# Normalised rows of tiles 2 and 3 of batch 0 turned by DMA as fp16 pairs, and the freed PSUM banks used as a third pair of accumulators

## Chip, cores, metric

One core of a Trainium2 chip runs the whole program. The metric is device time in microseconds for one launch, smaller is better. TensorE (PE, with its weight loads, PEld), VectorE (DVE), ScalarE (ACT), GpSimd (POOL) and SyncE (SP, which issues the DMAs) each run their own list of instructions in order, and wait for each other by semaphores.

## The reference, cut to what matters

```
q1 = fake_quant(layernorm(x)); q2 = fake_quant(ctx)          # 8 bits, scale and zero point
x  = x + tanh(g_xattn) * (q1 @ q2)                           # x: 2 x 512 x 1024, ctx: 2 x 1024 x 1024
h  = layernorm(x)
routing = softmax(mean(h[:, 179:511]) @ router_W.T + router_b)   # 8 experts, rank 16
base = h @ W.T + b                                           # W: 1024 x 1024, f32
lora = einsum(h @ A, B, routing) * 2
x  = x + tanh(g_ffn) * (base + lora)
```

## The kernel before

The 1024 rows of x are eight tiles `t` of 128 rows, 0 to 3 of batch 0 and 4 to 7 of batch 1. K is the 1024 columns as 8 blocks of 128, and `n` is one half (512 columns) of an output row. Each engine's list is written out by hand, an order of calls such as `low_rows(4)`, and that order differs from engine to engine.

Attention. SP loads context blocks `c` (0 to 7 batch 0, 8 to 15 batch 1). ACT makes them 8-bit (`quantise_ctx`, L554), and DVE, POOL or ACT subtracts 128 into fp16 `ctx_q` (`centre_ctx`, L758, L470, L563). A tile of x gets mean and variance on DVE (`ln1_stats`, L713), a power on POOL (`ln1_rsqrt`, L460), 8-bit rows on DVE (`quantise_x`, L753), and fp16 rows on ACT (`centre_x`, L543). Tiles 0 to 3 are turned by TensorE into the two PSUM banks `tr` (`transpose_xq`), tiles 4 to 7 by a DMA (`transpose_rows`). PE multiplies (`attend_step`, `attend_half`, L1179: four matmuls a call) and sums the context's columns (`column_sum_step`; for batch 1 DVE sums them first, `sum_ctx`, L767). DVE adds both to x (`attention_out` L799, which counts `x1_done`; `correct_x` L789).

Second layernorm and f32 matmul. f32 operands are kept as a high part and a low part (what is left), and every product is three matmuls: hi_hi, hi_lo, lo_hi. Loads of W, A and B come in 12 pieces. ACT makes the high part of each in order (`piece_high`, L568), and POOL the low part (`piece_low`, L483). Pieces 0 to 3 are columns n = 0 of W, 4 to 7 are n = 1, 8 and 9 are A, and 10 and 11 are B.

In batch 0 each tile goes through TensorE: ACT writes normalised f32 rows (`normalised`, L574), PE turns four blocks a call into a bank of `tr` (`transpose_xhat`, L1215), ACT copies out the high part (`xt_high`, L581), DVE the low part (`xt_low`, L869) and sums of the columns for the router (`query_part`, L862). In batch 1 each tile goes through DMA: ACT writes the rows as fp16 (`high_rows`, L594), DVE writes them in f32 (`ln2_norm`, L824) and the remainder as fp16 (`low_rows`, L834), SP turns both with DMAs in the memory of the context loads, `raw` (`transpose_high` L329, `transpose_low` L337), and ACT and DVE copy them back (`high_back` L600, `low_back` L839). DVE sums both (`query_high`, L847, `query_low`, L855).

PE's base product (`base_term`, L1246, four matmuls a call; `base`, L1220 to L1222, twelve a call) and `lora_up` share one accumulator pair of a tile, and DVE's `final` (L921) frees it. Both attention and base use `acc[t % 2]`, two pairs of banks. `router(b)` needs `query(b)`, hence the sums of all of a batch's tiles; `lora_down(b)` needs the turned rows of all four. POOL adds the bias to x (`add_bias`, L490) once ACT has added the row constant (`add_row_constant`, L606).

SP has one list, too. A transfer that must wait holds up all behind it. Its loads of context 8 to 15 go to four slots of `raw`, and the normalised pairs and the 8-bit rows lie in the same slots: `xhat_rows(t)` takes slots 0 and 1 for an even tile, and 2 and 3 for an odd one.

## Time and profile before

| | us |
|---|---|
| median of three runs | 168.04 (167.78 to 168.17) |
| the profiled execution | 167.92 |
| its span, first to last instruction | 166.0 |
| PE busy | 155.0 |
| DVE busy | 115.5 |
| ACT busy | 78.3 |
| POOL busy | 58.9 |

The span is what the trace covers. The 1.92 us between it and the execution's time lie around it. A matmul's duration in the trace (about 390 ns) is longer than the distance to the next one's start, as they are pipelined, so costs on PE are read from one start to the next.

### The profile page before, as it was taken

The page shows a single profiled execution, that of the slowest core. Times are in us where ns is not written, and L with a number is a line of the kernel's source. Part 1 is how long each engine was busy: PE and PEld are TensorE (multiplying, and loading weights), DVE is VectorE, ACT ScalarE, POOL GpSimd, SP SyncE. Part 2 cuts the span into 40 slices and gives each one's busy share as a digit, 9 for nine tenths or more (in the row PEclk, how much of TensorE's full clock was granted, in tenths as well). Part 3 has the DMA queues.
Part 4 walks back from the last instruction along what each step waited for, and adds up shares of the span by engine and source line. Part 5 has one row for each costly group of instructions (what it writes and reads, how often), then busy time and mean ns, then how long its engine had stood idle before and what let it go on. Part 6 is the DMA issues. An engine that isn't in the chain of part 4 may idle for free.

```text
span 166.0 us, 2243 instructions
## 1 busy us (share of the span) xinstructions
PE 155.0 (93%) x744; PEld 111.6 (67%) x744; DVE 115.5 (70%) x221; ACT 78.3 (47%) x93; POOL 58.9 (35%) x51
## 2 busy tenths in 40 slices
PE   0959999799999999999999999999999999999992
PEld 0324455388888878888776844678887788888880
DVE  0899789699977938998987989989785353011112
ACT  3099998798976899956110520222572300000000
POOL 3136437969990706950060201101019920000000
PEclk9999999999999999999999999999999999999999
DMA  3999999999873000116960090074540005010131
GB/s 99 386 419 414 396 393 392 338 362 405 325 252 136 0 0 0 67 63 188 194 172 18 21 226 11 0 167 85 99 94 2 0 0 192 4 63 0 69 120 63
DMA packets 23581, 25.87 MB, mean 156 GB/s; under 512 B 14738, under 2 KB 16018, under 8 KB 23570
## 3 DMA queue, kind: packets, MB, share of 16 engines
q1 hardware_dynamic: 23426, 25.73, 48.1%
q8 instruction: 6, 0.10, 0.3%
q14 instruction: 5, 0.04, 0.1%
q10 hardware_dynamic: 144, 0.00, 0.0%
HBM read 18.39 MB, written 4.19 MB: 136 GB/s over the span
## 4 chain that ended last, share of the span: by engine, by line
PE 79%; DMA 12%; SPq 4%; ACT 2%; DVE 1%; issue 1%; DVEq 0%
PE acc L1246 20%; PE acc L1220 13%; PE acc L1221 13%; PE acc L1222 13%; PE acc L1179 9%; DMA w_land<-ctx 7%; DMA w_land<-w_t 5%; SPq L347 2%; PE t_ps L1220 2%; PE tr L1215 2%; PE t_ps L1222 2%; PE t_ps L1221 2%; SPq L312 1%; ACT early_u L554 1%; ACT w_hi L568 1%; PE misc L1280 1%
## 5 line engine op out<-in xcount | busy, mean ns | idle before, releaser
L1220 PE MATMUL acc<-w_hi,xt_hi 128*128 128x512 f32 x80 | 31.7, 396 | 0.0
L1222 PE MATMUL acc<-w_hi,xt_lo 128*128 128x512 f32 x80 | 31.2, 390 | 0.0
L1221 PE MATMUL acc<-w_lo,xt_hi 128*128 128x512 f32 x80 | 31.2, 389 | 0.0
L921 DVE SCALAR_TENSOR_TENSOR x_sb<-acc,th,x_sb 128x512 f32<-128x512 f32 x15 | 11.0, 746 | 21.6 <-PE acc L1222 21.6
L490 POOL TENSOR_TENSOR x_sb<-x_sb,gbias 128x1024 f32<-128x1024 f32 x8 | 19.8, 2487 | 16.7 <-ACT x_sb L606 11.6
L1179 PE MATMUL acc<-ctx_q,xq_t 128*128 128x512 f16 x96 | 22.2, 380 | 0.0
L713 DVE BATCH_NORM_STATS2 stats<-x_sb 128x6 f32<-128x512 f32 x32 | 21.9, 686 | 0.5 <-DMA x_sb<-x 0.4
L483 POOL TENSOR_TENSOR w_lo<-w_land,w_hi 128x1024 fp32r<-128x1024 f32 x8 | 19.0, 2388 | 3.2 <-ACT w_hi L568 3.2
L1220 PEld LDWEIGHTS acc<-w_hi,xt_hi 128*128 128x128 f32 x80 | 15.0, 188 | 3.4
L1222 PEld LDWEIGHTS acc<-w_hi,xt_lo 128*128 128x128 f32 x80 | 15.0, 188 | 3.2
L1221 PEld LDWEIGHTS acc<-w_lo,xt_hi 128*128 128x128 f32 x80 | 15.0, 188 | 3.0
L543 ACT ACTIVATE raw<-xq_u,mid_neg 128x1024 f16<-128x1024 uint8 (+1 forms) x9 | 9.4, 1045 | 15.8 <-issue 15.8
L1179 PEld LDWEIGHTS acc<-ctx_q,xq_t 128*128 128x128 f16 x96 | 8.9, 97 | 11.1 <-issue 1.5
L465 POOL TENSOR_TENSOR rstd<-var_eps,neg_half 128x1 f32<-128x1 f32 x8 | 4.9, 617 | 27.7 <-DVE var_eps L810 27.6
L799 DVE SCALAR_TENSOR_TENSOR x_sb<-acc,gain,x_sb 128x512 f32<-128x512 f32 x16 | 11.9, 746 | 2.9 <-PE acc L1179 2.7
L1246 PE MATMUL acc<-w_hi,xt_hi 128*128 128x512 f32 x48 | 13.3, 406 | 0.0
L1246 PE MATMUL acc<-w_hi,xt_lo 128*128 128x512 f32 x48 | 12.8, 398 | 0.0
L1246 PE MATMUL acc<-w_lo,xt_hi 128*128 128x512 f32 x48 | 12.6, 394 | 0.0
L460 POOL TENSOR_TENSOR rstd<-var_eps,neg_half 128x1 f32<-128x1 f32 x8 | 5.7, 718 | 18.2 <-DVE var_eps L730 18.1
L554 ACT ACTIVATE early_u<-w_land,par,inv_s 128x1024 uint8<-128x1024 f32 x8 | 9.8, 1236 | 4.4 <-DMA w_land<-ctx 4.3
L600 ACT ACTIVATE xt_hi<-raw 128x1024 fp32r<-128x1024 f16 x4 | 4.2, 1060 | 12.7 <-DMA raw<-raw 6.4
L554 ACT ACTIVATE ctx_u<-raw,par,inv_s 128x1024 uint8<-128x1024 f32 x8 | 9.8, 1231 | 0.8 <-DMA raw<-ctx 0.7
(101 smaller groups left out, 266.3 us busy)
## 6 DMA issues: line engine op xcount, KB each, us to landing
w_land<-ctx SPq DMA_DIRECT2D x8, 512.0 KB, 8.9
w_land<-w_t SPq DMA_DIRECT2D x8, 512.0 KB, 6.8
raw<-ctx SPq DMA_DIRECT2D x8, 512.0 KB, 4.8
out<-x_sb SPq DMA_DIRECT2D x15, 256.0 KB, 2.1
x_sb<-x SPq DMA_DIRECT2D x7, 512.0 KB, 7.1
x_sb<-x SPq DMA_DIRECT2D x2, 256.0 KB, 3.8
b_land<-b_t SPq DMA_DIRECT2D x2, 256.0 KB, 7.7
a_land<-a_t SPq DMA_DIRECT2D x2, 256.0 KB, 7.5
```

The costliest lines, as they stand in the source:

```text
L483: nc.gpsimd.tensor_tensor(pieces[i][2], piece_raw(i), pieces[i][1].bitcast(F32), ALU.subtract).then_inc(w_lo_done, 1)
L490: nc.gpsimd.tensor_tensor(x_sb[:, t % XS, :], x_sb[:, t % XS, :], gbias[:, :], ALU.add).then_inc(xb_ready, 1)
L543: nc.scalar.activation(xq_rows(t)[:, cols], xq_u8[:, cols], ACT.Identity, bias=mid_neg[:, :], accum_out=total).then_inc(xq_rows_ready, parts)
L554: nc.scalar.activation(ctx_8bit(c), ctx_raw(c), ACT.Identity, bias=par[:, Z2:Z2 + 1], scale=inv_s[:, 1:2]).then_inc(ctx_u8_ready, 1)
L713: return nc.vector.bn_stats(stats[:, i, h, :], x_sb[:, t % XS, h * 512:(h + 1) * 512])
L799: nc.vector.scalar_tensor_tensor(out=sl, in0=attend_acc(t)[n][:, :], scalar=gain[:, 0:1], in1=sl, op0=ALU.mult, op1=ALU.add).then_inc(x1_d ...
L921: nc.vector.scalar_tensor_tensor(out=sl, in0=base_acc(t)[n][:, :], scalar=th[:, 1:2], in1=sl, op0=ALU.mult, op1=ALU.add).then_inc(final_do ...
L1179: mm = nc.tensor.matmul(attend_acc(t)[n][:, :], xq_t[:, t % TB, k, :], ctx_q[:, k, n * 512:(n + 1) * 512], start=(k == 0), stop=(k == K - 1))
L1220: nc.tensor.matmul(dst, lhs_hi, rhs_hi, start=first, stop=False)
L1221: nc.tensor.matmul(dst, lhs_hi, rhs_lo, start=False, stop=False)
L1222: return nc.tensor.matmul(dst, lhs_lo, rhs_hi, start=False, stop=last)
L1246: nc.tensor.matmul(base_acc(t)[n][:, :], lhs[:, t % TB, k, :], rhs[:, k, n * 512:(n + 1) * 512], start=(term == "hi_hi" and k == 0), stop= ...
```

## The change

Tiles 2 and 3 of batch 0 take the road that the tiles of batch 1 have: `high_rows`, `ln2_norm`, `low_rows`, two DMA transposes, `high_back`, `low_back`, `query_high` and `query_low` take the place of `normalised`, `transpose_xhat`, `xt_high`, `xt_low` and `query_part`. The constant XD = 2 is the first tile that does. The banks `tr` are then free after tile 1, and `banks` is a list of three pairs. Since `raw` now holds the pairs of tiles 2 and 3 first, the loads of context 8 to 11 wait until these are used. The order of the calls is written anew on all five engines: context 0 and 1 are loaded before tile 1 of x, the router's weights and the bias sooner, W's pieces 6 and 7 last, and the context of batch 1 after the transposes. Before `lora_down(0)`, PE has 33 calls of `base_term` (nine of them on tile 2) where it had 21.

```diff
+        XD = 2
...
+        banks = acc + [tr]
         def attend_acc(t):
-            return acc[t % 2]
+            return banks[(0, 1, 0, 1, 1, 2, 0, 1)[t]]
         def base_acc(t):
-            return acc[t % 2]
+            return banks[(0, 1, 2, 0, 2, 0, 1, 2)[t]]
...
             def load_ctx(c):
-                if K <= c < K + 4:
-                    wait_centred(sp, K - 1)
-                if K + 2 <= c < K + 4:
-                    wait_rows_taken(sp, 2 * (c - K) - 4)
-                    wait_rows_taken(sp, 2 * (c - K) - 3)
+                if c in (K, K + 2):
+                    sp.wait_ge(xh_in[2 + (c - K) // 2], 16)
+                    sp.wait_ge(xl_in[2 + (c - K) // 2], 16)
+                elif c in (K + 1, K + 3):
+                    t = 2 + (c - K) // 2
+                    sp.wait_ge(xt_hi_ready, NH * (t + 1))
+                    sp.wait_ge(xt_lo_ready, NH * (t + 1))
+                    sp.wait_ge(q_high, query_tiles(t))
+                    sp.wait_ge(q_low, query_tiles(t))
                 if c >= K + 4:
                     sp.wait_ge(ctx_u8_ready, c - 3)
                 sp.dma_start(ctx_raw(c), ctx[c // K, (c % K) * P:(c % K + 1) * P, :]).then_inc(ctx_in[c % K], 16)
...
+            load_ctx(0)
+            load_ctx(1)
             load_x(1)
-            load_ctx(0)
+            load_ctx(2)
             load_x(2)
-            load_ctx(1)
-            load_ctx(2)
-            load_ctx(4)
             load_ctx(3)
             load_x(3)
+            load_ctx(4)
             load_ctx(5)
             load_ctx(6)
+            load_router()
             load_ctx(7)
-            load_piece(5)
             load_piece(0)
+            load_piece(8)
+            load_piece(4)
             load_piece(1)
             load_piece(2)
+            load_bias()
+            load_piece(3)
+            load_piece(5)
+            load_piece(9)
+            load_x(4)
+            load_piece(11)
+            load_x(6)
+            load_piece(10)
+            load_piece(6)
+            load_piece(7)
+            transpose_high(2)
+            load_x(5)
+            transpose_low(2)
+            transpose_high(3)
+            transpose_low(3)
             load_ctx(8)
-            load_piece(3)
-            load_piece(4)
-            load_x(6)
-            load_router()
-            load_piece(7)
-            load_piece(6)
-            load_piece(11)
-            load_piece(8)
-            load_piece(10)
-            load_x(4)
-            load_piece(9)
             load_ctx(9)
+            load_ctx(10)
+            load_ctx(11)
             load_ctx(12)
-            load_ctx(10)
-            load_x(5)
             load_ctx(13)
-            load_ctx(11)
-            load_bias()
             load_ctx(14)
             load_ctx(15)
             store(0, 0)
             store(0, 1)
+            transpose_rows(4)
             load_x(7)
             store(1, 0)
-            transpose_rows(4)
             transpose_rows(5)
             store(1, 1)
             transpose_rows(6)
+            transpose_rows(7)
             store(2, 0)
             store(2, 1)
-            transpose_rows(7)
             transpose_high(4)
+            transpose_low(4)
             store(3, 0)
-            transpose_low(4)
+            transpose_low(5)
             transpose_high(5)
+            transpose_high(6)
             store(3, 1)
-            transpose_low(5)
-            transpose_high(6)
             transpose_low(6)
...
+            ln1_rsqrt(4)
+            ln1_rsqrt(5)
             piece_low(11)
...
+                if t < TB:
+                    wait_centred(act, K - 1)
+                    for i in range(TB):
+                        wait_rows_taken(act, i)
+                if t >= XD + 2:
+                    act.wait_ge(xh_in[t - 2], 16)
+                if t == TB:
                     act.wait_ge(ctx_u8_ready, 2 * K - 2)
-                else:
+                elif t == TB + 1:
...
@@ -641,7 +662,6 @@
             centre_x(3)
             piece_high(1)
             piece_high(2)
-            quantise_ctx(8)
             piece_high(3)
             piece_high(4)
             normalised(0, 0)
@@ -651,45 +671,42 @@
             xt_high(0, 1)
             piece_high(6)
             piece_high(7)
+            normalised(1, 0)
+            xt_high(1, 0)
+            normalised(1, 1)
+            high_rows(2)
+            xt_high(1, 1)
+            high_back(2)
+            scaled_bias()
+            high_rows(3)
+            add_row_constant(0)
             piece_high(8)
-            centre_ctx(8)
-            normalised(1, 0)
-            normalised(1, 1)
-            quantise_ctx(9)
-            xt_high(1, 0)
-            xt_high(1, 1)
-            centre_ctx(9)
-            normalised(2, 0)
-            normalised(2, 1)
-            quantise_ctx(10)
-            xt_high(2, 0)
             piece_high(9)
-            quantise_ctx(11)
-            xt_high(2, 1)
-            normalised(3, 0)
-            normalised(3, 1)
-            xt_high(3, 0)
             piece_high(10)
-            xt_high(3, 1)
-            piece_high(11)
-            centre_ctx(10)
-            quantise_ctx(12)
-            add_row_constant(0)
-            router_exp(0)
-            centre_ctx(11)
-            scaled_bias()
-            centre_ctx(12)
-            quantise_ctx(13)
-            centre_ctx(13)
+            high_back(3)
             add_row_constant(1)
             add_row_constant(2)
+            quantise_ctx(8)
+            centre_ctx(8)
...
+            router_exp(0)
+            quantise_ctx(10)
+            centre_ctx(10)
+            quantise_ctx(11)
+            centre_ctx(11)
+            quantise_ctx(12)
+            quantise_ctx(13)
+            centre_ctx(12)
             quantise_ctx(14)
+            centre_x(4)
+            centre_ctx(13)
             centre_ctx(14)
-            add_row_constant(3)
             quantise_ctx(15)
-            centre_x(4)
             centre_ctx(15)
             centre_x(5)
+            add_row_constant(3)
...
-                    terms = q_part[:, :, :]
+                dve.wait_ge(q_high, query_tiles(TB * (b + 1) - 1))
+                dve.wait_ge(q_low, query_tiles(TB * (b + 1) - 1))
+                first = 0
+                if b == 0 and XD == 2:
+                    dve.wait_ge(q_parts, parts_until(1, NH - 1))
+                    first = 1
+                terms = q_part[:, first:2 * len(q_tiles), :]
                 nc.vector.reduce_sum(q_sum[:, :], terms.rearrange("p j k -> p k j"), AX_X).then_inc(q_ready, 1)
...
+            correct_x(2, 0)
             xt_low(0, 0)
-            ln2_stats(1, 0)
-            ln2_stats(1, 1)
-            attention_out(2, 1)
+            correct_x(2, 1)
             xt_low(0, 1)
-            correct_x(2, 0)
             ln2_coef(1)
...
             attention_out(3, 0)
+            correct_x(3, 1)
             ln2_stats(2, 1)
-            correct_x(3, 1)
+            row_constant(0)
             attention_out(3, 1)
             ln2_coef(2)
             ln2_stats(3, 0)
             xt_low(1, 0)
             query_part(1, 0)
+            row_constant(1)
+            ln2_norm(2)
             xt_low(1, 1)
             query_part(1, 1)
             ln2_stats(3, 1)
-            xt_low(2, 0)
+            low_rows(2)
             ln1_stats(4, 0)
-            query_part(2, 0)
             ln2_coef(3)
-            xt_low(2, 1)
-            query_part(2, 1)
+            ln2_norm(3)
+            row_constant(2)
+            low_rows(3)
+            low_back(2)
+            query_high(2)
+            query_low(2)
+            query_high(3)
+            low_back(3)
+            query_low(3)
+            query(0)
             ln1_stats(4, 1)
...
             base_term(0, 0, "hi_hi", 0)
-            base_term(0, 0, "lo_hi", 0)
             base_term(0, 0, "hi_lo", 0)
             base_term(0, 0, "hi_hi", 1)
+            base_term(0, 1, "hi_hi", 0)
             base_term(0, 0, "hi_lo", 1)
-            base_term(0, 1, "hi_hi", 0)
+            base_term(0, 0, "lo_hi", 0)
             base_term(0, 1, "hi_hi", 1)
+            transpose_xhat(1, 0)
             base_term(0, 0, "lo_hi", 1)
-            transpose_xhat(1, 0)
-            transpose_xhat(1, 1)
             base_term(0, 1, "lo_hi", 1)
             base_term(1, 0, "hi_hi", 0)
             base_term(1, 0, "hi_lo", 0)
+            transpose_xhat(1, 1)
             base_term(1, 1, "hi_hi", 0)
+            base_term(0, 1, "lo_hi", 0)
+            base_term(0, 1, "hi_lo", 0)
+            base_term(1, 1, "lo_hi", 0)
+            base_term(1, 0, "hi_hi", 1)
             base_term(1, 1, "hi_hi", 1)
-            transpose_xhat(2, 0)
-            base_term(1, 0, "hi_hi", 1)
+            base_term(1, 1, "lo_hi", 1)
+            base_term(1, 1, "hi_lo", 1)
+            base_term(2, 0, "hi_hi", 0)
+            base_term(2, 1, "hi_hi", 0)
+            base_term(0, 1, "hi_lo", 1)
             base_term(1, 0, "hi_lo", 1)
-            transpose_xhat(2, 1)
-            base_term(1, 1, "lo_hi", 1)
+            base_term(2, 0, "hi_hi", 1)
+            base_term(2, 1, "hi_lo", 0)
+            base_term(2, 0, "hi_lo", 0)
+            base_term(1, 0, "lo_hi", 1)
             base_term(1, 1, "hi_lo", 0)
-            base_term(0, 1, "hi_lo", 1)
-            transpose_xhat(3, 0)
-            base_term(1, 1, "hi_lo", 1)
-            transpose_xhat(3, 1)
-            base_term(0, 1, "hi_lo", 0)
-            base_term(0, 1, "lo_hi", 0)
+            base_term(2, 1, "hi_hi", 1)
+            base_term(1, 0, "lo_hi", 0)
+            base_term(2, 0, "lo_hi", 1)
+            base_term(2, 0, "hi_lo", 1)
+            base_term(2, 1, "hi_lo", 1)
+            router(0)
             lora_down(0, 0, halfk)
```

## Rows read from the trace of the kernel before

**Rows 1.** The page: busy time of the engines, share of the span, instructions.
```profile
PE 155.0 (93%) x744; PEld 111.6 (67%) x744; DVE 115.5 (70%) x221; ACT 78.3 (47%) x93; POOL 58.9 (35%) x51
```
**Rows 2.** Busy time by stretch: PE, PEld, DVE, ACT, POOL, granted clock, DMA share, GB/s.
```profile
33.90:55.60 21.70, 21.70 (x109) 18.03 (x108) 18.93 (x40) 18.62 (x26) 15.76 (x12) 1.00 0.75 272
55.60:162.70 107.10, 107.08 (x499) 81.25 (x497) 69.53 (x124) 34.82 (x39) 25.88 (x17) 1.00 0.29 72
```
**Rows 3.** Timeline of PE: start, duration, line, operation, count, and the idle time before.
```profile
31.96 0.66 PE L1215 MATMUL tr<-ident,xhat 128*128 128x128 f32 x4 [1.04 <-ACT xhat L574]
...
33.67 1.17 PE L1246 MATMUL acc<-w_hi,xt_hi 128*128 128x512 f32 x4
...
44.68 1.98 PE L1246 MATMUL acc<-w_hi,xt_hi 128*128 128x512 f32 x8
46.50 0.60 PE L1215 MATMUL tr<-ident,xhat 128*128 128x128 f32 x4
46.86 1.17 PE L1246 MATMUL acc<-w_hi,xt_hi 128*128 128x512 f32 x4
47.87 1.08 PE L1246 MATMUL acc<-w_lo,xt_hi 128*128 128x512 f32 x4
```
**Rows 4.** Timeline of ACT before that wait, and the DVE step that it needs.
```profile
29.64 0.21 DVE L815 TENSOR_SCALAR ln_bias<-rstd,mv 128x1 f32<-128x1 f32 x1
...
30.15 1.06 ACT L568 ACTIVATE w_hi<-w_land 128x1024 fp32r<-128x1024 f32 x1 [1.51 <-DMA w_land<-w_t]
```
**Rows 5.** Timeline: tile 4 on the road by DMA (ACT, DVE, SP), and one reduction.
```profile
93.95 1.24 ACT L594 ACTIVATE raw<-x_sb,ln_bias,rstd 128x1024 f16<-128x1024 f32 x1
95.15 0.80 DVE L824 TENSOR_SCALAR xhat<-x_sb,mv,rstd 128x1024 f32<-128x1024 f32 x1
95.22 1.26 SPq L329 DMA_TRANSPOSE raw<-raw  x1
95.98 1.23 DVE L834 TENSOR_TENSOR raw<-xhat,raw 128x1024 f16<-128x1024 f32 x1
98.39 1.06 ACT L600 ACTIVATE xt_hi<-raw 128x1024 fp32r<-128x1024 f16 x1 [3.20 <-DMA raw<-raw]
...
103.55 0.68 DVE L839 CAST xt_lo<-raw 128x1024 fp32r<-128x1024 f16 x1
...
121.52 1.21 DVE L855 TENSOR_REDUCE q_part<-raw 128x8 f32<-128x1024 f16 x1
```
**Rows 6.** Timeline of DVE and POOL at 66 us, and the same DVE step later.
```profile
66.53 5.21 POOL L490 TENSOR_TENSOR x_sb<-x_sb,gbias 128x1024 f32<-128x1024 f32 x2 [1.49 <-ACT x_sb L606]
...
66.69 2.78 DVE L767 TENSOR_TENSOR ctx_colsum<-ctx_q 128x1024 f16<-128x1024 f16 x1
...
75.04 0.68 DVE L767 TENSOR_TENSOR ctx_colsum<-ctx_colsum,ctx_q 128x1024 f16<-128x1024 f16 x1
```
**Rows 7.** Timeline: statistics of tiles 2 and 3 ready (DVE), POOL's low parts between.
```profile
41.88 4.77 POOL L483 TENSOR_TENSOR w_lo<-w_land,w_hi 128x1024 fp32r<-128x1024 f32 x2
...
42.86 0.20 DVE L815 TENSOR_SCALAR ln_bias<-rstd,mv 128x1 f32<-128x1 f32 x1
...
49.57 0.20 DVE L815 TENSOR_SCALAR ln_bias<-rstd,mv 128x1 f32<-128x1 f32 x1
```
**Rows 8.** DMA: GB/s in 40 slices of 4.15 us, and issues with KB each and us to landing.
```profile
GB/s 99 386 419 414 396 393 392 338 362 405 325 252 136 0 0 0 67 63 188 194 172 18 21 226 11 0 167 85 99 94 2 0 0 192 4 63 0 69 120 63
...
raw<-ctx SPq DMA_DIRECT2D x8, 512.0 KB, 4.8
...
raw<-raw SPq DMA_TRANSPOSE x8, 3.1
```
**Rows 9.** Costliest groups on ACT of context 8 to 15: busy us, mean ns.
```profile
L554 ACT ACTIVATE ctx_u<-raw,par,inv_s 128x1024 uint8<-128x1024 f32 x8 | 9.8, 1231 | 0.8 <-DMA raw<-ctx 0.7
L563 ACT ACTIVATE ctx_q<-ctx_u,mid_neg 128x1024 f16<-128x1024 uint8 x8 | 9.1, 1140 | 0.1
```
**Rows 10.** Timeline of PE: batch 1's first attention half.
```profile
82.54 1.03 PE L1179 MATMUL acc<-ctx_q,xq_t 128*128 128x512 f16 x4
```

More of the change, by code:

```diff
@@ L178, in gated_block @@
         xl_ready = sem("xl_ready")
-        xh_in = [sem(f"xh_in{t}") for t in range(TB)]
-        xl_in = [sem(f"xl_in{t}") for t in range(TB)]
+        xh_in = [sem(f"xh_in{t}") for t in range(T)]
+        xl_in = [sem(f"xl_in{t}") for t in range(T)]
         q_high = sem("q_high")
@@ L850, in query_low @@
                 i = q_tiles.index(t % TB)
[L851 to L852 removed]
+                dve.wait_ge(xl_in[t], 16)
+                if t >= TB and i == 0:
                     dve.wait_ge(q_ready, 1)
@@ L1063, in _ @@
             correct_x(5, 0)
-            row_constant(5)
-            correct_x(5, 1)
-            attention_out(4, 1)
-            ln1_coef(7)
-            ln2_stats(4, 1)
-            quantise_x(7)
-            correct_x(6, 0)
-            correct_x(6, 1)
-            ln2_coef(4)
-            final(3, 0)
-            correct_x(7, 0)
-            ln2_norm(4)
-            low_rows(4)
-            final(3, 1)
-            correct_x(7, 1)
-            attention_out(5, 0)
+            ln1_coef(7)
@@ L1080, in _ @@
+            quantise_x(7)
+            attention_out(4, 1)
+            ln2_stats(4, 1)
+            final(2, 1)
+            correct_x(5, 1)
+            final(3, 0)
+            ln2_coef(4)
+            ln2_norm(4)
+            final(3, 1)
+            attention_out(5, 0)
+            low_rows(4)
+            attention_out(5, 1)
+            correct_x(6, 0)
             ln2_stats(5, 0)
-            attention_out(5, 1)
             ln2_stats(5, 1)
             attention_out(6, 0)
+            correct_x(6, 1)
@@ L1084, in _ @@
+            ln2_coef(5)
             low_back(4)
             ln2_norm(5)
+            low_rows(5)
+            attention_out(6, 1)
+            correct_x(7, 0)
+            attention_out(7, 0)
             ln2_stats(6, 0)
-            attention_out(6, 1)
-            ln2_coef(5)
             ln2_stats(6, 1)
-            attention_out(7, 0)
             ln2_coef(6)
+            low_back(5)
+            ln2_norm(6)
+            correct_x(7, 1)
+            attention_out(7, 1)
+            low_rows(6)
@@ L1092, in _ @@
             ln2_stats(7, 0)
-            low_rows(5)
-            attention_out(7, 1)
-            ln2_norm(6)
             ln2_stats(7, 1)
-            query_high(5)
-            low_back(5)
-            row_constant(6)
-            low_rows(6)
+            row_constant(4)
             ln2_coef(7)
             query_low(5)
+            row_constant(5)
             ln2_norm(7)
@@ L1406, in _ @@
             attend_half(6, 1, 0)
-            attend_half(6, 1, 1)
             attend_half(7, 0, 1)
-            base_term(4, 0, "hi_hi", 0)
             attend_half(7, 1, 0)
             base_term(4, 1, "hi_hi", 0)
-            base_term(4, 0, "lo_hi", 0)
+            base_term(4, 0, "hi_hi", 0)
+            base_term(4, 0, "hi_hi", 1)
+            base_term(4, 1, "hi_lo", 0)
+            attend_half(6, 1, 1)
             base_term(4, 1, "hi_hi", 1)
             attend_half(7, 1, 1)
-            base_term(4, 0, "hi_hi", 1)
+            base_term(4, 1, "lo_hi", 1)
+            base_term(4, 0, "hi_lo", 1)
+            base_term(4, 0, "lo_hi", 0)
             base_term(4, 0, "lo_hi", 1)
-            base_term(4, 1, "lo_hi", 1)
             base_term(4, 1, "hi_lo", 1)
+            base_term(4, 1, "lo_hi", 0)
+            base(5, 1, 0, halfk)
+            base(5, 0, 0, halfk)
+            base(5, 1, halfk, K)
             base_term(4, 0, "hi_lo", 0)
-            base_term(4, 0, "hi_lo", 1)
-            base(5, 1, 0, halfk)
-            base_term(4, 1, "hi_lo", 0)
-            base_term(4, 1, "lo_hi", 0)
-            base(5, 0, 0, halfk)
             base(5, 0, halfk, K)
+            base(6, 0, 0, halfk)
+            base(6, 0, halfk, K)
+            base(6, 1, 0, halfk)
+            router(1)
             lora_down(1, 0, halfk)
-            router(1)
             lora_down(1, halfk, K)
             route_column(1)
-            base(5, 1, halfk, K)
+            base(6, 1, halfk, K)
             lora_up(4, 0)
@@ L1433, in _ @@
             lora_up(5, 0)
-            base(6, 0, 0, halfk)
-            base(6, 1, 0, halfk)
-            base(6, 0, halfk, K)
             lora_up(5, 1)
+            lora_up(6, 0)
+            lora_up(6, 1)
             base(7, 0, 0, halfk)
+            base(7, 1, 0, halfk)
             base(7, 0, halfk, K)
-            lora_up(6, 0)
-            base(6, 1, halfk, K)
-            lora_up(6, 1)
-            base(7, 1, 0, halfk)
             lora_up(7, 0)
```

212 lines of the change are left out of this document (100 added, 112 removed).

## The prediction

> **What bounds the kernel now.** First the page's busy times: PE has 155.0 of the 166.0 us, DVE 115.5, the others far less [rows 1]. Then the table of stretches shows where PE is full: 21.70 of 21.70 us from 33.9, and 107.08 of 107.10 us to its last matmul at 162.7, all at granted clock 1.00 [rows 2]. So from 33.9 us on there is no wait to win back. The end moves if PE gets less work, if it begins that stretch sooner, or if a new wait appears. Ahead of the stretch, the timeline of PE shows one large wait: 1.04 us at the first `transpose_xhat`, at 31.96, for ACT's normalised rows [rows 3]. ACT came late because it had waited 1.51 us for piece 4 of W and cast it until 31.2; DVE's coefficient was there at 29.85 [rows 4].
>
> **What PE loses.** In the middle of the full stretch, eight matmuls of `base_term` take 46.50 − 44.68 = 1.82 us, so a call of four takes 0.91. The four transposes of half a tile and the four matmuls behind them take 47.87 − 46.50 = 1.37, so the transposes cost 0.46 [rows 3]. Tiles 2 and 3 have four such groups: 4 × 0.46 = 1.84 us less. All other matmuls stay; they are only moved.
>
> **The start.** Contexts 0 and 1 now load ahead of x tile 1, so ACT casts both first. Tile 1's statistics and fp16 rows are later, but PE has other calls ahead of them. I walked the new lists of DVE, ACT and POOL with the old durations. The last context block of batch 0 still arrives twelfth half megabyte in the queue, so PE finishes tile 0's attention within some tenths of before. Piece 4 is now loaded before pieces 1 to 3, and context 8 (a load and 1.23 us of ACT [rows 9]) has left this place. ACT can normalise at about 30.4, and PE, not ACT, then sets the first transpose, at about 31.2 instead of 31.96: 0.7 us won. Bounds: 1.04 won (the whole wait [rows 3]), and 0.5 lost if the small router load, moved ahead of context 7, holds it up.
>
> **Piece 7.** It moves to the end of the loads: 25 half megabytes (13.1 MB) are in front of or in it. The first nine slices of the old run moved 3199 GB/s × 4.15 us = 13.3 MB by 37.35 us [rows 8], so it lands near 36.9. ACT casts it in 1.06 [rows 4]: 38.0, and then writes `normalised(1, 0)` by 38.8. PE starts the base products at 33.67 − 0.7 = 33.0 [rows 3], has six calls before the one that needs piece 7 (33.0 + 5.5 = 38.5), and a seventh before the transposes of tile 1 (39.4). Slack 0.5, so I charge 0, and 1.5 us if the queue is 2 us late.
>
> **The pairs on the new road.** The first product of tile 2 is PE's twentieth call with two transposes before it: 33.0 + 19 × 0.91 + 0.9 = 51.2. Tile 2's coefficient is there at 42.86 or sooner [rows 7]. `high_rows` 1.24, from the DMA's issue to `high_back` 3.17, the copy 1.06 [rows 5]: 48.5. Slack 2.7. PE then has calls of tiles 0 and 1 as cover until 33 calls and two transposes are done: 33.0 + 30.0 + 0.9 = 63.9, where it needs `query(0)` for the router, and then all of xt for `lora_down`.
>
> Tile 3 is the late one. DVE now has instructions that POOL can shut out. Behind an `add_bias` of POOL, `sum_ctx` took 2.78 us, without one 0.68 [rows 6]. In batch 0 this road adds six that read two tensors of SBUF or run as fast as the casts (`ln2_norm` 0.80, `low_rows` 1.23, `low_back` 0.68 [rows 5], two of each), while POOL makes low parts of 2.39 each [rows 7]. In my walk `ln2_norm(2)` waits 1.3 for such a part and `low_back(3)` 1.5. That makes coefficient 3 about 50.5 (49.57 before [rows 7]), `high_rows(3)` 51.8, `low_rows(3)` 53.0, its transpose back at 53.1 + 3.2 = 56.3. On DVE, `low_back(2)` and three reductions of 1.21 [rows 5] last until 57.4, then the wait, `low_back(3)`, one more reduction: `query(0)` at about 61.0. PE needs it at 63.9. Slack 2.9, cost 0; without this cover each us of lateness costs one.
>
> The Trainium skill ("SBUF — State Buffer", section "Who interferes with whom") says that DVE in a 2-port mode, or with two SBUF inputs against a GpSimd instruction that reads SBUF, shares one port pair with GpSimd, and that the later one fully blocks. The 2.78 us against 0.68 agree.
>
> **What waits on SP.** The transposes wait for DVE and ACT, and behind them in SP's list stand x tile 5 and contexts 8 to 15. Tile 5 is first read after `query(0)`: no cost. Context 8 goes out at about 54.4 and lands 4.8 later [rows 8], at 59.2, where before its cast was at 26. ACT then has eight casts of 1.23 and eight of 1.14 [rows 9], with the softmax's exponential (PE's router at 64.4, so about 65.4) and `centre_x(4)` between: four are done before the exponential, and 65.9 + 6 × 2.37 + 1.15 = 81.3. PE's work from the router (lora_down 24 matmuls, 3 calls, five `lora_up`, two halves of `base(3, 0)` and one `lora_up`, at 0.91 per four) brings batch 1's attention to 82.7 (82.54 before [rows 10]), and the last four contexts are used at 83.6. Slack 2.3, cost 0. More base work lies in front of it than before, so less follows.
>
> The third pair of accumulators takes away waits that [rows 2] shows as none: 0 won. In batch 1, my walk has tile 5's low part back at 112 for a product at 114, and `query(1)` at 128 for a router at 134. Cost 0. The last `final` and stores are the same.
>
> **Sum.** 166.0 − 1.84 − 0.7 = 163.5 us of span. With the 1.92 around it 165.4; the profiled execution lies 0.12 under the median of 168.04, so 165.5.
>
> **Rivals.**
> 1. Piece 7 late. For: its last place, with 0.5 slack, and slices of 338 and 362 GB/s just before [rows 8]. Against: nothing is queued behind it. 2 us late gives 165.5 + 1.5 = 167.0.
> 2. The gain is used up by a wait of 2.5 us in batch 1's order, from 82 to 125 us: 168.0. For: DVE had few gaps there. Against: the walk finds none over its slack.
> 3. DVE shut out (slower). If all six instructions wait a whole POOL part, that is 14.3 us, of which 2.8 are in the walk. Already three more, 7.2, bring `query(0)` to 68.2; PE stands 4.3 us at the router: 169.8. It decides from 2.9 + 2.5 = 5.4 us of lateness. Against: POOL waits for pieces and powers and has gaps.
> 4. Context late (slower): ACT's contexts beyond 2.3 + 2.5 = 4.8 us late, 6 us say, give 169.2. For: all eight now start 30 us later. Against: the memory queue is empty by then [rows 8].
> 5. Transposes slower than in batch 1 (slower). At twice 3.17 us, the two of tile 3 that follow each other come back 6.3 late: a wait of 3.4, 168.9. Against: the same tile shape took 3.1 in eight cases [rows 8].
>
> The Trainium skill ("VectorE: DVE Perf Modes", section "The three transpose paths") gives 1309 ns for a 128×128 block by DMA against 390 on TensorE, and advises TensorE where PSUM will do. Eight blocks would be an estimated 10.5 us, two transposes in a row 14.7 us late, the router 11.8 late, 177 in all. The trace speaks against it: eight blocks in 3.1 to 3.2 us [rows 5, 8].
>
> **Chances.** Forecast 0.62 (165.5; own range 164.8 to 166.3), rival 1 0.16 (to 167.6), rival 2 0.07, rival 3 0.07, rival 4 0.05, rival 5 0.03. Within 0.2% (0.34 us) is about what a measurement of this kernel cannot tell from no change. So faster 0.62 + 0.16 = 0.78, same 0.07, slower 0.15. Low end: 165.5 less the 0.34 left of the 1.04 wait and a few tenths at the start, 164.7. High end: through rival 2, 168.3. That leaves out the slower cases.
>
> **What would show it.** No `transpose_xhat` after tile 1, and PE full from 33 us on; the first transpose near 31.2; the piece 7 cast by 38; `query(0)` at 60 to 62 with PE at the router near 64; batch 1's attention from about 82.7 with no wait for `ctx_q`. It is wrong if PE waits before the router, at the hi_hi products of n = 1, or at attention 4, or if contexts of batch 0 come later.

## The result, and the profile after

The changed kernel takes 167.30 us (five runs, 167.08 to 167.35) against 168.17 for the kernel before on the same chip (five runs, 167.78 to 168.38). The ratio is 0.9944, with an interval of 0.9925 to 0.9964. It is 0.9 us faster, where 2.5 were forecast, and lies inside the range. Its profiled execution took 167.08 us, with a span of 165.0 us where the forecast had 163.5. In all that follows, medians and ratios leave out seven runs that took over 1.5% more than the shortest of their kernel.

The page after, to be read against [rows 1] and [rows 8]: busy times, clock and GB/s in slices of 4.125 us, and the two issues that the forecast leaned on.

```profile
PE 155.2 (94%) x728; PEld 110.7 (67%) x728; DVE 119.8 (73%) x223; ACT 78.5 (48%) x89; POOL 60.2 (37%) x51
...
PEclk9987999999999999999999999999999999999999
...
GB/s 101 375 417 414 345 369 394 378 377 23 4 191 64 181 296 304 160 210 75 209 228 45 19 191 191 4 127 0 160 38 115 12 0 0 0 66 271 48 64 64
...
raw<-ctx SPq DMA_DIRECT2D x8, 512.0 KB, 4.9
...
raw<-raw SPq DMA_TRANSPOSE x12, 3.1
```

The table of stretches after (columns as in [rows 2]): the full stretch, and one piece of the start.

```profile
33.90:161.70 127.80, 127.74 (x595) 98.02 (x593) 92.95 (x165) 54.97 (x61) 43.89 (x28) 1.00 0.42 116
10.50:14.40 3.90, 3.86 (x17) 1.79 (x17) 2.72 (x9) 2.58 (x4) 1.58 (x2) 0.56 1.03 419
```

PE has 16 instructions less, as it should. From 33.9 us to its last matmul it is full, as before, but for one small gap below. So of the 1.5 us of span that are missing no more than that gap lies in this stretch; the rest was lost before. The timeline of PE after, against [rows 3] and [rows 10], says where.

```profile
14.40 0.59 PE L1186 MATMUL acc<-ctx_q,xq_t 128*128 128x512 f16 x2
...
32.43 0.65 PE L1234 MATMUL tr<-ident,xhat 128*128 128x128 f32 x4 [0.38 <-ACT xhat L590]
...
39.70 1.24 PE L1271 MATMUL acc<-w_hi,xt_hi 128*128 128x512 f32 x4
40.91 0.66 PE L1234 MATMUL tr<-ident,xhat 128*128 128x128 f32 x4
...
65.60 0.55 PE L1305 MATMUL misc<-router_sb,q_sum 128*1 128x8 f32 x16
...
84.46 1.90 PE L1198 MATMUL acc<-ctx_q,xq_t 128*128 128x512 f16 x8
```

The first transpose is at 32.43, later than the 31.96 of before and than the 31.2 of the forecast. It still waits for ACT, though only 0.38 us, because PE too comes later. The call at 39.70 takes 1.21 us to the next start instead of 0.91: 0.3 us inside it are a wait for piece 7. The transposes of tile 1, forecast for 39.4, start at 40.91. That is 1.5 us, the whole miss of the span: 165.0 − 40.91 = 124.1, and the forecast had 163.5 − 39.4 = 124.1. (By the medians the miss is 1.8, as this profiled execution lies 0.2 under its kernel's median.)

What ACT and DVE waited for there, against [rows 4] (timeline after):

```profile
20.68 1.24 ACT L570 ACTIVATE early_u<-w_land,par,inv_s 128x1024 uint8<-128x1024 f32 x1 [0.32 <-DMA w_land<-ctx]
...
29.67 2.01 ACT L584 ACTIVATE w_hi<-w_land 128x1024 fp32r<-128x1024 f32 x2 [1.62 <-DMA w_land<-w_t]
30.78 0.22 DVE L832 TENSOR_SCALAR ln_bias<-rstd,mv 128x1 f32<-128x1 f32 x1
31.58 1.50 ACT L590 ACTIVATE xhat<-x_sb,ln_bias,rstd 128x512 f32<-128x512 f32 x2
...
37.86 1.06 ACT L584 ACTIVATE w_hi<-w_land 128x1024 fp32r<-128x1024 f32 x1 [2.70 <-DMA w_land<-w_t]
39.09 1.07 ACT L584 ACTIVATE w_hi<-w_land 128x1024 fp32r<-128x1024 f32 x1 [0.16 <-DMA w_land<-w_t]
```

Before `normalised(0, 0)` ACT casts two pieces in one group, 3 and then 4, and here it waits 1.62 us for piece 3. Two other times are late: context 7 is taken at 20.68 (before, its cast was at 19.55), and tile 0's coefficient is there at 30.99 (29.85 before). The DMA issues on SP, by issue time, show two loads in the way. The issue of the router's bias, behind that of its weights, takes 7.06 us of SP's list, so that context 7 goes out at 14.90 (7.16 before). And the half megabyte of bias is issued ahead of piece 3. Piece 3 itself goes out at 21.95, just when the cast of context 7 ends (20.68 + 1.24 = 21.92), as `load_piece` waits for that cast; before, it went out at 21.93 and its cast began at 27.58, here at 29.67.

```profile
7.31 0.44 SPq L367 DMA_DIRECT2D router_sb<-router_t  x1
7.79 7.06 SPq L368 DMA_DIRECT2D rb_sb<-router_b  x1
14.90 0.51 SPq L359 DMA_DIRECT2D w_land<-ctx  x1
...
19.44 0.47 SPq L371 DMA_DIRECT2D gbias<-bias  x1
21.95 0.88 SPq L364 DMA_DIRECT2D w_land<-w_t  x2
```

The middle went by the forecast. Tiles 2 and 3 on the new road, against [rows 5 to 7] (timeline after, DVE, ACT and POOL):

```profile
42.70 0.20 DVE L832 TENSOR_SCALAR ln_bias<-rstd,mv 128x1 f32<-128x1 f32 x1
42.94 1.24 ACT L614 ACTIVATE raw<-x_sb,ln_bias,rstd 128x1024 f16<-128x1024 f32 x1
45.81 1.83 DVE L841 TENSOR_SCALAR xhat<-x_sb,mv,rstd 128x1024 f32<-128x1024 f32 x1 [1.15 <-PE tr L1234]
47.48 1.06 ACT L621 ACTIVATE xt_hi<-raw 128x1024 fp32r<-128x1024 f16 x1 [1.17 <-DMA raw<-raw]
51.33 0.20 DVE L832 TENSOR_SCALAR ln_bias<-rstd,mv 128x1 f32<-128x1 f32 x1
51.44 0.81 DVE L841 TENSOR_SCALAR xhat<-x_sb,mv,rstd 128x1024 f32<-128x1024 f32 x1
...
54.05 0.69 DVE L857 CAST xt_lo<-raw 128x1024 fp32r<-128x1024 f16 x1
...
57.09 2.40 POOL L506 TENSOR_TENSOR x_sb<-x_sb,gbias 128x1024 f32<-128x1024 f32 x1
58.02 2.02 DVE L857 CAST xt_lo<-raw 128x1024 fp32r<-128x1024 f16 x1
...
61.26 0.23 DVE L900 TENSOR_REDUCE q_sum<-q_part 128x8 f32<-128x40 f32 x1
...
80.99 1.15 ACT L579 ACTIVATE ctx_q<-ctx_u,mid_neg 128x1024 f16<-128x1024 uint8 x1
```

The first pair is copied by 48.5 (forecast 48.5), tile 3's coefficient comes at 51.5 (50.5), `query(0)` at 61.3 (61.0), and the last context is centred from 80.99 (81.3). PE needs `query(0)` at 65.6 and the contexts from 84.46 on, with no wait.

### The profile page after: what moved, and what is told of

Read it like the earlier page. It is cut to its first block, busy times and chain, and to the rows that moved or that the text cites. A ratio compares the mean times of both kernels' runs of the same rounds, so it can differ in the third digit from the quotient of the medians.

```text
span 165.0 us, 2227 instructions
## 1 busy us (share of the span) xinstructions
PE 155.2 (94%) x728; PEld 110.7 (67%) x728; DVE 119.8 (73%) x223; ACT 78.5 (48%) x89; POOL 60.2 (37%) x51
## 4 chain that ended last, share of the span: by engine, by line
PE 78%; SPq 8%; DMA 8%; ACT 2%; issue 0%; DVE 0%; DVEq 0%
PE tr L1271 13%; PE acc L1271 13%; PE acc L1239 8%; PE acc L1241 8%; PE acc L1240 8%; PE acc L1198 7%; DMA w_land<-w_t 5%; SPq L368 4%; DMA w_land<-ctx 3%; PE tr L1241 3%; PE tr L1239 3%; PE tr L1240 3%; PE t_ps L1239 2%; PE t_ps L1240 2%; PE t_ps L1241 2%; PE tr L1198 2%
## 5 line engine op out<-in xcount | busy, mean ns | idle before, releaser
L1239 PE MATMUL acc<-w_hi,xt_hi 128*128 128x512 f32 x48 | 19.2, 400 | 0.0
L1240 PE MATMUL acc<-w_lo,xt_hi 128*128 128x512 f32 x48 | 18.7, 390 | 0.0
L1241 PE MATMUL acc<-w_hi,xt_lo 128*128 128x512 f32 x48 | 18.7, 390 | 0.0
L614 ACT ACTIVATE raw<-x_sb,ln_bias,rstd 128x1024 f16<-128x1024 f32 x6 | 7.5, 1242 | 9.1 <-DVE ln_bias L832 9.1
L1166 PE MATMUL acc<-ones 128*128 128x512 f16 x18 | 7.3, 572 | 3.9 <-DMA x_sb<-x 3.9
L939 DVE SCALAR_TENSOR_TENSOR x_sb<-tr,th,x_sb 128x512 f32<-128x512 f32 x5 | 3.7, 749 | 10.1 <-PE tr L1241 10.1
L584 ACT ACTIVATE w_hi<-w_land 128x1024 fp32r<-128x1024 f32 x8 | 8.4, 1056 | 5.1 <-DMA w_land<-w_t 5.1
L1239 PEld LDWEIGHTS acc<-w_hi,xt_hi 128*128 128x128 f32 x48 | 9.0, 188 | 2.0
L1241 PEld LDWEIGHTS acc<-w_hi,xt_lo 128*128 128x128 f32 x48 | 9.0, 188 | 1.9
L1240 PEld LDWEIGHTS acc<-w_lo,xt_hi 128*128 128x128 f32 x48 | 9.0, 188 | 1.9
```

The costliest lines, as they stand in the source:

```text
L584: nc.scalar.activation(pieces[i][1], piece_raw(i), ACT.Copy).then_inc(w_hi_ready, 1)
L1239: nc.tensor.matmul(dst, lhs_hi, rhs_hi, start=first, stop=False)
L1240: nc.tensor.matmul(dst, lhs_hi, rhs_lo, start=False, stop=False)
L1241: return nc.tensor.matmul(dst, lhs_lo, rhs_hi, start=False, stop=last)
```

## The experiments

All edits are made to the changed kernel. The table is the whole of it; the text behind goes through it. All moments are starts, in us, read from each kernel's timeline: "first" is ACT's cast of the first context, "piece 3" and "piece 7" are ACT's casts of these, "coefficient" is tile 0's `ln_bias` on DVE, T00 and T10 are the first transposes of tile 0 and of tile 1 on PE. "Before" is the median of the kernel before, taken beside.

| kernel | first | piece 3 | coefficient | T00 | piece 7 | T10 | span | median | before |
|---|---|---|---|---|---|---|---|---|---|
| forecast | – | – | – | 31.2 | 36.9 | 39.4 | 163.5 | 165.5 | 168.04 |
| changed | 7.33 | 29.67 | 30.78 | 32.43 | 39.09 | 40.91 | 165.0 | 167.30 | 168.17 |
| long warm-up | 6.74 | 30.01 | 30.18 | 32.77 | 38.69 | 40.95 | 164.9 | 167.26 | 168.03 |
| router load last | – | – | – | – | – | – | – | 166.72 | 168.03 |
| both | 7.19 | 29.82 | 30.00 | 32.59 | 38.63 | 40.76 | 164.7 | 166.46 | 168.03 |
| spare transposes | 7.12 | 30.45 | 30.62 | 33.22 | 39.11 | 41.40 | 167.2 | 169.21 | 168.03 |
| both + bias last | 6.80 | 28.37 | 29.58 | 31.14 | 37.07 | 39.31 | 163.3 | 165.37 | 168.27 |
| both + rows first | 7.07 | 31.54 | 29.86 | 31.13 | 38.83 | 40.64 | 164.7 | 166.58 | 168.27 |
| bias last alone | 7.32 | 28.36 | 30.77 | 31.89 | 38.07 | 40.07 | 164.0 | 166.08 | 168.27 |
| old start, first try | 8.88 | 28.00 | 32.48 | 33.60 | 37.68 | 41.79 | 165.8 | 167.03 | 168.27 |
| old start, second try | 8.60 | 28.50 | 30.67 | 32.15 | 37.37 | 40.26 | 164.2 | 166.07 | 168.22 |
| two spare reductions | 6.89 | 27.27 | 29.68 | 30.94 | 37.31 | 39.13 | 163.1 | 165.54 | 168.22 |
| six spare reductions | 7.50 | 27.90 | 30.32 | 31.58 | 37.98 | 39.80 | 167.0 | 170.02 | 168.22 |
| router and bias last | 7.44 | 27.86 | 30.28 | 31.54 | 37.60 | 39.66 | 163.6 | 165.72 | 168.22 |

Span less T10 is 123.9 to 124.1 in every row but the two whose edit puts work behind T10 (spare transposes, six reductions): all that the other edits do is done when tile 1 is turned.

Each row of moments is one execution, so it scatters. The kernel with spare transposes has the start of the changed kernel unaltered, and yet its T00 is 0.79 and its T10 0.49 later. Differences under half a us in one column are not relied on below unless the medians agree or several rows do.

**The granted clock at the start.** In 10.50 to 14.40 PE ran at 0.56 of its clock (mostly at 1.2 of 2.4 GHz) after a wait of 2.12 us, where before the clock had stayed at 1.00 after waits of 1.61 and 0.31. More warm-up matmuls fill that wait.

```diff
-            warm_up(12)
+            warm_up(21)
```

> The changed kernel with the first warm-up lengthened from 12 to 21 matmuls, so that PE does not stand idle from 8.4 to 10.5 us and the granted clock should not fall from 10.5 to 14.4. Theory A (two limits lie side by side at the start: PE's low clock, and the memory queue behind the router load, which makes context 7 and piece 3 late): the first matmul of attention comes about 1.5 us sooner (12.9 instead of 14.4), but the first turned rows of tile 0 stay at 32.2 to 32.4, and the time falls by at most 0.2 us. Rival B (the low clock alone cost the start): the time falls by 1.1 to 1.5 us.

Measured: 167.26, ratio 0.9954 (0.9936 to 0.9971). The clock was full and the first attention matmul at 12.90 instead of 14.40, and nothing was won. The five executions of the changed kernel say the same: the two with the lowest mean clock (0.988 and 0.990) are its shortest, 167.08 and 167.26. The timeline of the long warm-up shows that its 1.5 us end in a longer wait for the same piece:

```profile
30.01 2.00 ACT L584 ACTIVATE w_hi<-w_land 128x1024 fp32r<-128x1024 f32 x2 [2.54 <-DMA w_land<-w_t]
...
32.77 0.66 PE L1234 MATMUL tr<-ident,xhat 128*128 128x128 f32 x4 [1.31 <-ACT xhat L590]
```

**The router load**, moved from ahead of context 7 to the end of the loads:

```diff
-            load_router()
             load_ctx(7)
...
             load_piece(7)
+            load_router()
```

> The changed kernel with the router load moved from ahead of context 7 to behind piece 7 of W. Theory A: context 7 lands at about 19.6 instead of 20.7, piece 3 a us sooner than 29.7, piece 7 some 0.8 sooner than 39.1; PE, late by its low clock, is then the limit, tile 0's rows are turned at about 32.05 instead of 32.43, and the 0.3 us wait for piece 7 goes: 0.6 to 0.7 us less. Rival B: no gain but the 0.3 of piece 7. Rival C (the router load alone cost the start): 1.2 to 1.5 us less.

Measured: 166.72 (166.61 to 167.34), ratio 0.993 (0.9911 to 0.9948). That is 0.6 us less by the medians and 0.2 by the ratios, whose intervals overlap, so this run does not choose between theory A and rival B. No row of its trace is used, as its profiled execution took 267.75 us. Then both edits at once:

> Both edits together. Theory A: more than the sum of the two, as each alone leaves the other limit: tile 0's rows turned at about 31.2, no wait for piece 7, 1.3 to 1.5 us less than the changed kernel, so about 165.8. Rivals B and C: no more than the better one of the two alone (plus 0.3).

Measured: 166.46, ratio 0.9907 (0.989 to 0.9924); 0.8 us by the medians and 0.6 by the ratios, under the 1.3 expected. Contexts 5 to 7 are now cast without a wait, the coefficient is there at 30.2, and still PE waits 1.15 us at T00, for piece 3 at 29.82. So neither the clock nor the router alone set T00: with both out of the way ACT still waited 2.54 us for piece 3.

The router load does cost something, and the rows show it free of the scatter. ACT's cast of context 7 starts 13.34 to 13.40 us after that of the first context in the four kernels that have this load ahead of context 7 (changed, long warm-up, spare transposes, bias last alone), and 12.69 to 12.74 after it in the six that have it last in the same start order: 0.65 us.

**The transposes.** Four groups of four f32 transposes are put back (into `t_ps`, and nobody reads them) between the last base calls before the router.

```diff
+            def spare_turns():
+                pe.wait_ge(x_corrected, NH * TB)
+                for i in range(HB):
+                    nc.tensor.transpose(t_ps[:, i * P:(i + 1) * P], ident32[:, :], ident32[:, :])
```

> The changed kernel with 16 transposes of f32 blocks by PE put back in four groups of four between base products ahead of the router. They turn a constant into a bank that nobody reads then, so nothing is added but their time on PE. If the four groups that the change took away were worth 4 x 0.46 us, and nothing else in the full stretch hides them: 1.8 us slower than the changed kernel. If the stretch had slack or waits that they fill: less, down to 0.

Measured: 169.21, ratio 1.0072 (1.0055 to 1.0088): 1.9 us over the changed kernel by the medians, 2.2 by the ratios. Behind T10 its span has 125.8 us where the changed kernel has 124.1, so 1.7 of it lie in the full stretch. The timeline shows the same 1.36 from group to group (a call of base 0.91 and 0.45 for four transposes) as before the change:

```profile
62.31 0.60 PE L1312 MATMUL t_ps<-ident 128*128 128x128 f32 x4
62.66 1.16 PE L1271 MATMUL acc<-w_hi,xt_lo 128*128 128x512 f32 x4
63.66 0.60 PE L1312 MATMUL t_ps<-ident 128*128 128x128 f32 x4
```

**The bias load.** On top of both, the bias goes behind piece 7 too. `scaled_bias` reads it at about 48 us.

```diff
-            load_router()
             load_ctx(7)
...
             load_piece(2)
-            load_bias()
             load_piece(3)
...
             load_piece(7)
+            load_bias()
+            load_router()
...
-            warm_up(12)
+            warm_up(21)
```

> The kernel with the long warm-up and the late router load, and also the bias load moved from ahead of piece 3 to behind piece 7. Theory D (the first turned rows of tile 0 wait for ACT, and ACT for piece 3, which the change put behind the bias at the end of the queue): piece 3 is cast at 28.5 or sooner instead of 29.82, PE's 1.15 us wait at 32.59 goes, tile 0's rows are turned at about 31.4: 1.0 to 1.2 us less than with both edits, about 165.4. Rival E (the limit is DVE's coefficient or another load behind piece 3): 0 to 0.4 less.

Measured: 165.37, ratio 0.984 (0.9818 to 0.9862), the fastest kernel here. In its timeline PE no longer waits at T00, and T00 and T10 are where the forecast had them: 31.14 for 31.2, 39.31 for 39.4. Two later executions with the same start (the spare reductions below) have 30.94 and 31.58, 39.13 and 39.80.

```profile
28.37 2.01 ACT L584 ACTIVATE w_hi<-w_land 128x1024 fp32r<-128x1024 f32 x2 [1.50 <-DMA w_land<-w_t]
31.14 0.66 PE L1234 MATMUL tr<-ident,xhat 128*128 128x128 f32 x4
37.07 1.06 ACT L584 ACTIVATE w_hi<-w_land 128x1024 fp32r<-128x1024 f32 x1 [0.28 <-DMA w_land<-w_t]
39.31 0.60 PE L1234 MATMUL tr<-ident,xhat 128*128 128x128 f32 x4
```

**ACT's order instead of the loads.** The other remedy for a late piece 3: ACT writes the normalised rows first (bias ahead of piece 3 as in the change).

```diff
-            piece_high(3)
-            piece_high(4)
             normalised(0, 0)
             normalised(0, 1)
+            piece_high(3)
             xt_high(0, 0)
+            piece_high(4)
+            xt_high(0, 1)
             piece_high(5)
-            xt_high(0, 1)
```

> The long warm-up and the late router load as in the one before, the bias left where the change has it, but ACT writes tile 0's two halves of normalised rows before it casts pieces 3 and 4, so that it doesn't wait for piece 3 first. Theory D: the first turned rows come at 31.4 instead of 32.59 although piece 3 lands no sooner, and 0.8 to 1.1 us go. Rival E: nothing goes, as the coefficient or PE itself is late.

Measured: 166.58, ratio 0.9909 (0.9888 to 0.993), the same as without this edit. T00 came at 31.13 without a wait, 1.5 us sooner than with both edits, and T10 only 0.1 sooner. The timeline shows who took it back:

```profile
31.13 0.60 PE L1234 MATMUL tr<-ident,xhat 128*128 128x128 f32 x4
38.83 1.06 ACT L584 ACTIVATE w_hi<-w_land 128x1024 fp32r<-128x1024 f32 x1 [0.18 <-DMA w_land<-w_t]
39.94 0.73 PE L1271 MATMUL acc<-w_hi,xt_hi 128*128 128x512 f32 x2 [0.44 <-ACT w_hi L584]
40.64 0.66 PE L1234 MATMUL tr<-ident,xhat 128*128 128x128 f32 x4
```

Piece 7 is cast until 39.9, and the base call that needs it stops in its middle. There were two limits one behind the other, piece 3 and then piece 7, and the bias stood ahead of both.

**The bias load alone**, with the router and the warm-up as in the change:

> The changed kernel with the bias load moved behind piece 7, and nothing else. Theory D with two further limits behind it (PE and DVE's coefficient, both late by context 7 and the clock): the first turned rows at 32.05 instead of 32.43, and piece 7 1.3 us sooner, so no wait at n = 1: 0.6 to 0.7 us less than the changed kernel. If the router load and not the bias holds piece 3: at most 0.3.

Measured: 166.08, ratio 0.9882 (0.9864 to 0.9901): 1.2 us under the changed kernel by the medians and 1.0 by the ratios, well over the 0.6 to 0.7 expected. In its timeline the next limit of T00 is the coefficient:

```profile
28.36 2.00 ACT L584 ACTIVATE w_hi<-w_land 128x1024 fp32r<-128x1024 f32 x2 [0.30 <-DMA w_land<-w_t]
30.77 0.21 DVE L832 TENSOR_SCALAR ln_bias<-rstd,mv 128x1 f32<-128x1 f32 x1
31.02 1.52 ACT L590 ACTIVATE xhat<-x_sb,ln_bias,rstd 128x512 f32<-128x512 f32 x2 [0.66 <-DVE ln_bias L832]
38.07 1.06 ACT L584 ACTIVATE w_hi<-w_land 128x1024 fp32r<-128x1024 f32 x1 [0.24 <-DMA w_land<-w_t]
40.07 0.60 PE L1234 MATMUL tr<-ident,xhat 128*128 128x128 f32 x4
```

Here the clock happened to stay at 1.00 and the first attention matmul was at 12.70, not 14.40; yet context 7 is taken at 20.68 and the coefficient comes at 30.77, as in the changed kernel (20.68 and 30.78). So the slow clock did not set the coefficient. Context 7 did: in every kernel with this start order the coefficient starts 10.1 us after ACT takes context 7 (20.68 and 30.78 in the changed kernel, 20.08 and 30.18 with the long warm-up, 20.68 and 30.77 here). The same distance stands in the six kernels where the router load is out of the way and context 7 comes 0.65 us sooner.

**The new order of the start.** Does the new order of contexts and x tiles (which the prediction put at some tenths) help or hurt? The old order of the start is put back on all engines (x tile 1 ahead of context 0 and so on; here SP's part), router and bias last. The places of the pieces of W stay as in the change:

```diff
+            load_x(1)
             load_ctx(0)
+            load_x(2)
             load_ctx(1)
-            load_x(1)
             load_ctx(2)
-            load_x(2)
+            load_ctx(4)
             load_ctx(3)
             load_x(3)
-            load_ctx(4)
             load_ctx(5)
...
```

> The changed kernel with the old order of the start on all engines up to tile 1's attention (x tile 1 ahead of context 0, tile 0's rows sooner, the old warm-ups), and with the router and bias loads behind piece 7. If the new order of the start costs PE its 0.5 us (first attention matmul 12.3 instead of 13.2): the first turned rows at about 31.0, 0.3 to 0.5 us less than with the new order and both loads late, so about 165.0. If it costs nothing: the same as that one.

Measured: 167.03, ratio 0.994 (0.9917 to 0.9963). This one did not answer: it also put `transpose_xq(3)` back behind `attend_half(2, 0, 1)`, DVE waited 1.87 us for it at 28.19 and made the coefficient late (32.48), and the granted clock was 0.53 from 10.88 to 14.49. The second try keeps `transpose_xq(3)` where the change has it and takes the long warm-up; it differs from the fastest kernel in the start order alone.

> The kernel with the long warm-up and with the router and bias loads behind piece 7, and with the old order of the start on all engines, but tile 3's 8-bit rows turned where the changed kernel turns them (in the earlier try the old place of that call made DVE wait for it). If the new order of the start costs PE time: first attention matmul a few tenths sooner, the first turned rows of tile 0 at 30.8 instead of 31.14, 0.2 to 0.5 us less than with the new order. If not: the same or slower.

Measured: 166.07, ratio 0.9864 (0.9835 to 0.9893), 0.7 us slower than the fastest by the medians and 0.4 by the ratios, whose intervals overlap. T10 is 0.95 later than there, and 0.46 to 1.13 later than in the two with spare reductions. So the new order of contexts and x tiles does not hurt, and by the traces helps by half a us or more; the forecast's 0.7 at the start, which came from the place of piece 4 and from context 8, is not what this run tests.

**The slack in front of the router.** Two and six spare reductions of 1.1 us on DVE, put ahead of `query(0)` in the fastest kernel:

```diff
+            spare_sums(2)
             query(0)
```

> The kernel with the long warm-up and both loads late, and two more reductions of 1.13 us on DVE right ahead of query(0); they sum a part of W's high part into a spare tile that nobody reads. There query(0) ended at 60.3 and PE needed it at 63.9, so if that slack of 3.6 us is real and nothing else hangs on DVE there: no change, within 0.2 us. If the pairs of tiles 2 and 3 are already on the critical path, or the work behind query(0) is: up to 2.3 us slower.

> The same with six such reductions, 6.8 us: past the slack of 3.6 us PE waits 3.2 us at the router, and the time rises by about 3.2 us. If DVE's lateness reaches the end by another way (the softmax, ln1 statistics of batch 1): nearer to 6.8. If it is hidden anyway: 0.

Measured: two give 165.54, ratio 0.985 (0.9817 to 0.9882), no change. Six give 170.02 (168.78 to 170.79), ratio 1.0096 (1.0056 to 1.0137). The timeline of the six:

```profile
60.65 6.83 DVE L906 TENSOR_REDUCE spare<-w_hi 128x8 f32<-128x1024 f32 x6
67.67 0.55 PE L1313 MATMUL misc<-router_sb,q_sum 128*1 128x8 f32 x16 [3.10 <-DVE q_sum L901]
```

A wait of 3.10 us, where 3.2 were expected. `query(0)` starts 7.36 us later than in the fastest kernel (60.05) and the router 3.74 later (63.93), of which 0.49 lie ahead of T10 (39.80 against 39.31). So the slack is some 3.6 us there, and behind it each us costs one, as the forecast said. Behind T10 the span has 127.2 us instead of 124.0, 3.2 more. Why the median is 4.65 over that of the fastest kernel, and not 3.2, stays open.

**The two loads alone**, without the long warm-up:

> The changed kernel with the router and bias loads behind piece 7 and the short warm-up it has. Beside the one with the long warm-up (165.4) it shows what PE's low clock costs once piece 3 is in time: up to 0.7 us (first turned rows at 31.9 instead of 31.14), if PE and not a load is then the limit; 0 if the clock does not matter even then.

Measured: 165.72, ratio 0.985 (0.9821 to 0.9878), 1.6 us under the changed kernel. From the change on, T10 goes 40.91, 40.07 (bias), 39.66 (and router), 39.31 (and warm-up); the medians 167.30, 166.08, 165.72, 165.37. The first step is clear of the scatter. The last two, of 0.4 each, are not: the intervals of the ratios overlap, and counted from the first context T10 is at 32.22 with the short warm-up and at 32.24 to 32.51 with the long one. So the low clock is worth nothing that can be told here, and the router load what its 0.65 us at context 7 lets through.

## Why the prediction was wrong

**What PE loses: right.** 1.84 us forecast. Putting sixteen transposes back cost 1.9 by the median, 1.7 of it in the full stretch.

**The start: this step failed.** It read "ACT can normalise at about 30.4, and PE, not ACT, then sets the first transpose, at about 31.2: 0.7 us won". Measured: 31.58, 32.43, and the base products at 34.14 instead of 33.0. The step asked where piece 4 had gone, because [rows 4] show ACT waiting for piece 4. It did not ask which piece ACT now casts last before the normalised rows. That is piece 3, which the change had put behind a half megabyte of bias. With the bias behind it, the cast came 1.3 us sooner and T00 0.54. The rest is context 7, which the router load held by 0.65 us, where I had a bound of 0.5 us lost. It comes in twice: the coefficient follows it by 10.1 us, and piece 3's load may not go out before it is cast. The lower bound of this step, 0.5 lost, is close to what was measured (0.47: 32.43 against 31.96), but by luck: the bound names the router load alone, and another execution of the same start had T00 at 33.22. Two of the signs of being wrong that the prediction names did show: contexts of batch 0 later, and a wait at the hi_hi products of n = 1.

**Piece 7: also wrong, hidden behind the first.** "It lands near 36.9", and "slack 0.5, so I charge 0". The bulk moved as I had reckoned: the first nine slices hold 3170 GB/s × 4.125 us = 13.1 MB by 37.1. But the last 0.09 MB took until 38.5, at a rate that fell step by step (table of stretches, GB/s in the last column):

```profile
36.00:36.50 0.50, 0.50 (x4) 0.41 (x3) 0.50 (x2) 0.00 (x0) 0.50 (x2) 1.00 1.07 393
...
37.00:37.50 0.50, 0.50 (x4) 0.42 (x3) 0.50 (x2) 0.00 (x0) 0.50 (x1) 1.00 0.37 139
...
38.00:38.50 0.50, 0.50 (x4) 0.42 (x3) 0.50 (x3) 0.50 (x1) 0.50 (x2) 1.00 0.07 29
38.50:39.00 0.50, 0.50 (x4) 0.41 (x3) 0.50 (x2) 0.42 (x1) 0.50 (x1) 1.00 0.00 0
```

ACT could take piece 6, the one in front, only at 37.86, and piece 7 at 39.09, 0.6 us after the last bytes moved. I had taken the rate of the full queue up to the last byte, and left out ACT's cast of piece 6. PE, itself 1.1 us late, waited only 0.3 there. In the kernel with the rows first PE was in time (T00 31.13), and piece 7 alone brought T10 to 40.64 instead of 39.4: 1.2 us. So rival 1 had the price nearly right (1.5). That the measured 167.30 lies near its 167.0 is not its work alone: in the changed kernel the late start took most of the loss first. The sum: 166.0 − 1.84 + 0.47 + 0.3 = 164.9, measured 165.0.

**The pairs on the new road: right.** Walk and trace are 0 to 1 us apart over 20 us. DVE shut out by POOL, which the walk charged with 1.3 and 1.5 us, cost 1.02 (1.83 against 0.81) and 1.33 (2.02 against 0.69, beside an `add_bias` of POOL from 57.09 on and not a low part), and the coefficient's `rstd` on POOL took 1.48 us beside 0.55 for the one before. The slack in front of the router is real (two reductions free, six cost 3.1). The Trainium skill ("SBUF — State Buffer", section "Who interferes with whom") has this blocking between DVE and GpSimd; the trace agrees, with 2.02 us against 0.69 for the same cast.

**What waits on SP, and the third accumulators: right.** Contexts of batch 1 within 0.3 us of the walk, attention at 84.46 without a wait for them. Rivals 2 to 5 did not happen: no wait in batch 1, the median of the twelve transposes is 3.1 us. The Trainium skill ("VectorE: DVE Perf Modes", section "The three transpose paths") gives 1309 ns for one 128×128 block; the 10.5 us for eight were an estimate from it (its advice for TensorE stands in the section "Rules for kernel authors"). The measurement decides against the estimate here.

## What to carry to other kernels

When loads are put in a new order, look at each wait anew: the one in the old profile names the transfer that was last then, not the one that will be last. List for each consumer what stands ahead of it in the queue, and ask of each whether it is needed that soon; here 0.5 MB of bias, read at 48 us, and 32 KB of router weights, read at 66, cost 1.6 of the 2.5 us forecast. And where two limits stand one behind the other, an experiment that takes one away may show nothing in the time: judge it by the moment it was to move (T00, T10) too. The last transfer of a long queue lands later than its bytes at the full rate say, here at 39.09 instead of 36.9.
